# Causal softmax attention on one core: the scores as three fp32r products of high and low parts, with the split made by ScalarE and VectorE

## The chip, the cores and the metric

One Trainium2 chip, one core. The metric is device time in microseconds (us) of one execution of the whole program, the median of the runs shown. TensorE is called PE in the profile, VectorE DVE, ScalarE ACT, GpSimd POOL and the DMA-issuing engine SP; PEld are TensorE's weight loads. L982 is line 982 of the kernel before.

## What is computed

A stack of six layers on x of 2 batches x 1024 tokens x 128 features. Each layer normalises x, transforms it and adds the result back. The fifth, which the change touches, is causal attention with 16 heads of 64:

```python
qkv = einsum('bsm,qhdm->bqhsd', x, W_qkv)
qk_rot = qk * cos + rotate_half(qk) * sin          # the first 32 of the 64 features of q and k
scores = einsum('bhqd,bhkd->bhqk', Q, K)
scores = where(causal, -inf, scores) / sqrt(64)
attn = softmax(scores, axis=-1)
out = einsum('bhqk,bhkd->bhqd', attn, V)
return einsum('bsh,dh->bsd', out, W_o)
```

The other layers are a ternary feed-forward (twice), a decay attention, and a mixture of 17 experts (fourth and sixth layer). Everything is held in fp32.

## The kernel before

Every layer is a phase with one instruction stream per engine, written by hand; semaphores alone order the engines against each other, and each engine works strictly through its own stream. The attention phase (`softmax_attention_phase`, called in the program as layer4) goes over 8 pairs of heads; the two heads of a pair lie on partitions 0-63 and 64-127. For each pair it goes over 16 steps: for each of the 2 batches the 8 query tiles of 128 tokens in the order `ORDER = [7, 0, 6, 1, 5, 2, 4, 3]`. Eight steps of one pair and one batch are called a phase of the pair here (`PHASE = 8`), and there are 16 of them. In step n of a phase, with query tile i, the scores have 128(i+1) columns; steps 0, 2, 4, 6 are large (i of 4 and up), steps 1, 3, 5, 7 small.

What each engine does in a step, in the order of its stream:

- PE (`steps` of the tensor stream, L1041): `scores` of step n (L982, in pieces of at most 512 columns, the two heads in turn) with the causal mask added by small bf16 products (L987); `times_v` for the step three before (L1019, L1023); the transposes of the probabilities of the step two before, head 0 (`turn`, L1001); one job; the transposes of head 1.
- The jobs of a phase (`JOBS`) are, in steps 0 to 3, the projections of q and k for the next phase ("rope" units u = 0 to 3, L961), in steps 4 and 5 the projection of v (L965), in steps 6 and 7 the output projection (L1032). All of them share the one PSUM tile `projected`, so that each job waits until the one before has been copied out (`projection_copied`).
- DVE (`steps` at L1172): the row maxima of the scores (`row_max`, L1152 for a large step with one instruction per head, L1157 for a small one); in a small step, the copy-out of the job of the large step before (`take_job`, for a rope unit L1135 and L1136); the reciprocal of the row sums; copies of odd-numbered transposed blocks into `probT` (L1069); `scale_head` (L1166); and at the end of a small step its own job.
- ACT (L1098): the exponentials of head 0 and head 1 (L1092), copies of even-numbered transposed blocks (L1074, in a large step the first one between the two exponentials, the second one behind both), `copy_spread`, and in steps 4 and 5 `copy_v`.
- POOL (`rope`, L934): for each rope unit `by_sin *= sin` (L938), then `q or k = by_cos + by_sin` (L941), which ends with `rope_done`; PE waits for the four units of a phase at its first scores.

The buffers around the change: `by_cos` and `by_sin` have two places each, q and k are whole (both batches). A phase's units u = 0 and 1 are both copied out in step 1, u = 2 and 3 both in step 3.

Of the kernel before, what the change touches and what calls it, by code (L numbers as in the profile page):

```python
# [5 lines left out]
ALU = mybir.AluOpType  # L6
ACT = mybir.ActivationFunctionType
F32 = mybir.dt.float32
# [5 lines left out]
P = 128  # L14
D = 128
B = 2
# [767 lines left out]
def softmax_attention_phase(nc, s, d, tag):  # L784
# [21 lines left out]
    with ExitStack() as ctx:  # L806
# [7 lines left out]
            return ctx.enter_context(nc.psum_tensor(f"{tag}_{name}", shape, F32))  # L814

        w_in, w_out = sb("w_in", [P, 3, P]), sb("w_out", [P, D])
        q, k = sb("q", [P, B, T]), sb("k", [P, B, T])
        v = sb("v", [P, NT, P])
        by_cos, by_sin = sb("by_cos", [P, 2, 512]), sb("by_sin", [P, 2, 512])
        prob = sb("prob", [P, NPROB, 2, T])  # L820
# [7 lines left out]
        out = ps("out", [P, 2, P])  # L828
        qk_loaded, v_loaded, w_out_loaded = sem("qk_loaded"), sem("v_loaded"), sem("w_out_loaded")
        projection_copied, proj_done, v_done = sem("projection_copied"), sem("proj_done"), sem("v_done")  # L830
        rope_step, rope_done = sem("rope_step"), sem("rope_done")
        score_done, max_done, exp_done = sem("score_done"), sem("max_done"), sem("exp_done")
        inverse_done = sem("inverse_done")
        turned_done, copied, pv_done = sem("turned_done"), [sem("even_copied"), sem("odd_copied")], sem("pv_done")
# [1 line left out]
        EXP0, TURNED0, COPIED0, PV0, HEAD0 = 1, NQ, 1, 2, 1  # L836
        block = ctx.enter_context(nc.Block())
        OWN = (slice(0, DK), slice(DK, P))

        def large(n):  # L840
            return STEPS[n][1] >= 4
# [34 lines left out]
        def has_job(p, n):  # L876
            kind, number, phase = job_at(n)
            if p is None:
                return False
            if isinstance(p, int) and p == 0 and kind == "mix" and phase == 0:  # L880
                return False
            return not (isinstance(p, int) and p == PAIRS - 1 and kind != "mix" and phase == 1)

        def before_job(p, n):

# [41 lines left out]
        @block.gpsimd  # L927
        def _(pool):
            for semaphore, free_at in ((exp_done, EXP0), (turned_done, TURNED0), (copied[0], COPIED0), (copied[1], COPIED0),
                                       (pv_done, PV0), (head_copied, HEAD0)):  # L930
                pool.sem_inc(semaphore, free_at)
            pool.wait_ge(s.tables_loaded, 16)

            def rope(half, b, u, jobs):  # L934
                kk, kind = UNITS[u]
                at = slice(512 * kk, 512 * kk + 512)
                pool.wait_ge(projection_copied, jobs + 1)
                pool.tensor_tensor(by_sin[:, u % 2, :], by_sin[:, u % 2, :], s.rope[:, 2 * kind + 1, at], ALU.mult)\  # L938
                    .then_inc(rope_step, 1)
                pool.wait_ge(rope_step, half * NU + (u + 1))  # L940
                pool.tensor_tensor((q, k)[kind][:, b, at], by_cos[:, u % 2, :], by_sin[:, u % 2, :], ALU.add)\  # L941
                    .then_inc(rope_done, 1)

            def steps(p, before):
                for n in iterations(p):
                    if p is not None and has_job(p, n) and job_at(n)[0] == "rope":
                        _, u, phase = job_at(n)
                        rope(half_of(p, n), 1 - phase, u, before_job(p, n))
            for u in range(NU):
                rope(0, 0, u, u)  # L950
            pairs(pool, steps)

        @block.tensor
        def _(pe):
# [14 lines left out]
            def scores(p, n):  # L969
                b, i = STEPS[n]  # L970
                if n % PHASE == 0:
                    pe.wait_ge(rope_done, p * (2 * NU) + (b * NU + NU))
                if large(n):
                    pe.wait_ge(exp_done, p * (2 * N) + (2 * n + EXP0))
                else:
                    pe.wait_ge(exp_done, p * (2 * N) + (2 * n - 1 + EXP0))
                cols = P * (i + 1)
                for at in range(0, cols, 512):
                    upto = min(at + 512, cols)
                    for head in range(2):  # L980
                        base = score_at(n, head)
                        pe.matmul(score[:, base + at:base + upto], q[OWN[head], b, P * i:P * i + P], k[OWN[head], b, at:upto],  # L982
                                  start=True, stop=(upto < cols), skip_group_check=True)
                for part in range(2):
                    for head in range(2):
                        lo = score_at(n, head) + P * i + DK * part
                        mm = pe.matmul(score[:, lo:lo + P - DK * part], s.mask_l[OWN[head], part, :],  # L987
                                       s.mask_r[OWN[head], part, DK * part:P], start=False, stop=(part == 1),
                                       skip_group_check=True)
                        if part == 1:  # L990
                            mm.then_inc(score_done, 1)
# [80 lines left out]
        def _(act):  # L1072
# [8 lines left out]
            def copy_spread(p, n):  # L1081
                act.wait_ge(pv_done, p * N + (n + 1 + PV0))
                act.wait_ge(head_copied, p * N + (n + HEAD0))
                copy(spread[:, :], out[:, 1, :]).then_inc(spread_copied, 1)

            def exp(p, n, head):
                i, at = STEPS[n][1], score_at(n, head)
                act.wait_ge(max_done, p * (2 * N) + (2 * n + head + 1))
                if head == 0:
                    last = QUADS[(n - NPROB) % N][-1][0] + 1  # L1090
                    act.wait_ge(turned_done, p * NQ + (last + TURNED0 - (NQ if n < NPROB else 0)))
                act.activation(prob[:, n % NPROB, head, 0:P * (i + 1)], score[:, at:at + P * (i + 1)], ACT.Exp,  # L1092
                               bias=neg_max[:, n, head:head + 1], accum_out=total[:, n, head:head + 1]).then_inc(exp_done, 1)

            for g in range(NV):
                copy_v(0, 0, g)

            def steps(p, before):  # L1098
                for n in iterations(p):
# [11 lines left out]
                    if p is not None and large(n):  # L1111
                        exp(p, n, 1)
                    copy_quad(act, copy, turns, m_turn, evens[1:] if large(n) else evens)
                    if p is not None and has_job(p, n) and job_at(n)[0] == "v":
                        _, g, phase = job_at(n)
                        copy_v(half_of(p, n), 1 - phase, g)
# [4 lines left out]
        def _(dve):  # L1121
# [8 lines left out]
            def rope(half, u):  # L1130
                kk, kind = UNITS[u]
                dve.wait_ge(proj_done, half * NU + (u + 1))
                if not (isinstance(half, int) and half == 0 and u < 2):
                    dve.wait_ge(rope_done, half * NU + (u - 1))
                dve.tensor_tensor(by_cos[:, u % 2, :], projected[:, :], s.rope[:, 2 * kind, 512 * kk:512 * kk + 512], ALU.mult)  # L1135
                dve.stream_shuffle(by_sin[:, u % 2, :], projected[:, :], HALVES_SWAPPED).then_inc(projection_copied, 1)  # L1136

            def take_job(p, before, n):
                if has_job(p, n):
# [28 lines left out]
            dve.wait_ge(s.tables_loaded, 16)  # L1168
            for u in range(NU):
                rope(0, u)  # L1170

            def steps(p, before):  # L1172
                for n in iterations(p):
# [12 lines left out]
                    if m is not None:  # L1186
                        scale_head(pair, m)
                    copy_quad(dve, dve.tensor_copy, turns, m_turn, odds[1:])
                    if p is not None and not large(n):
                        take_job(p, before, n)  # L1190
                if p is None:
# [394 lines left out]
```

## Time and profile before

| | us |
|---|---|
| runs (3): lowest, median, highest | 1578.45, 1579.85, 1582.1 |
| the profiled execution's own time | 1577.93 |
| its span in the profile | 1576.2 |
| busy PE / PEld / DVE / ACT / POOL in the span | 1351.2 / 1039.9 / 851.8 / 665.2 / 300.2 |
| `scores` products, L982 (768 records) | 160.7 |
| exponentials, L1092 | 189.0 |
| transposes, L1001 | 177.1 |

The attention phase runs from about 660 to 1310 us of the span. The slices of the page show PE at 90% and more and a full granted clock from 700 to 1300 us; DVE stands at 0.6, ACT at 0.5 and POOL at 0.2 there. An fp32 matmul leaves two records, an fp32r matmul one. Records of one engine overlap by about 0.1 us where instructions follow each other directly, since the end of one includes its write-out.

### The profile page before, as it was taken

To read this page: it belongs to the slowest core of one execution; us is meant where nothing else is said; L and a number is where in the kernel's file an instruction comes from. 1 tells how busy PE (TensorE), PEld (TensorE's weight loads), DVE (VectorE), ACT (ScalarE), POOL (GpSimd) and SP (SyncE) were. 2 spreads that over 40 slices of the span, in tenths; PEclk is the share of its full clock that TensorE was granted. 3 is DMA by queue.
4 is the path that set the end of the run, shared out by engine and by line. 5 is a ranking of instruction groups with operands and counts; after the bars stand their busy time and mean duration, and the time that the engine had idled before them with its cause. 6 is when DMAs were issued, how large, how long until landed. Compare 5 with 4: busy or idle time off the path is not lost. (4 is left out here: it accounts for less than half of the span.)

```text
span 1576.2 us, 30662 instructions
## 1 busy us (share of the span) xinstructions
PE 1351.2 (86%) x10938; PEld 1039.9 (66%) x10938; DVE 851.8 (54%) x2133; ACT 665.2 (42%) x1380; POOL 300.2 (19%) x291
## 2 busy tenths in 40 slices
PE   3759368756799999589999999999999996899997
PEld 1634335426699999356666666666666665799996
DVE  5553758764633333556666666666666655533333
ACT  2324324341344444145555555555555554344443
POOL 0006344100211111132222222222222201011110
PEclk9869669778699999689999999999999998999999
DMA  4000000000000000000000000000000000000001
GB/s 131 0 1 0 1 1 2 1 0 1 14 21 20 20 20 20 7 6 1 6 3 5 2 5 2 5 2 5 2 5 2 1 3 14 9 26 20 20 20 34
DMA packets 14126, 18.10 MB, mean 11 GB/s; under 512 B 2032, under 2 KB 8560, under 8 KB 13936
## 3 DMA queue, kind: packets, MB, share of 16 engines
q1 hardware_dynamic: 14064, 17.27, 3.7%
q8 instruction: 39, 0.64, 0.2%
q14 instruction: 23, 0.19, 0.0%
HBM read 16.22 MB, written 1.05 MB: 11 GB/s over the span
## 5 line engine op out<-in xcount | busy, mean ns | idle before, releaser
L1092 ACT ACTIVATE layer_prob<-layer_score,layer_neg_max 128x1024 f32<-128x1024 f32 (+7 forms) x256 | 189.0, 741 | 278.1 <-DVE layer_neg_max L1152 160.2
L1360 ACT ACTIVATE layer_hidden<-layer_up,layer_weights 128x512 f32<-128x512 f32 x272 | 185.7, 687 | 242.5 <-PE layer_up L1299 242.1
L1442 DVE SCALAR_TENSOR_TENSOR layer_acc<-layer_down,layer_gates,layer_acc 128x128 f32<-128x128 f32 x512 | 144.3, 345 | 257.8 <-PE layer_down L1305 257.8
L1305 PEld LDWEIGHTS layer_down<-layer_weights,layer_hidden 128*128 128x128 f32 x2176 | 266.6, 193 | 19.5 <-issue 8.9
L1305 PE MATMUL layer_down<-layer_weights,layer_hidden 128*128 128x128 f32 x2176 | 267.8, 277 | 8.1 <-DVE layer_acc L1427 8.1
L1001 PE MATMUL layer_turned<-ident,layer_prob 128*128 128x128 f32 x1152 | 177.1, 281 | 19.4 <-ACT layer_probT L1074 18.5
L1069 DVE COPY layer_probT<-layer_turned 128x384 f32<-128x384 f32 (+1 forms) x192 | 93.4, 487 | 158.4 <-PE layer_turned L1001 157.3
L1001 PEld LDWEIGHTS layer_turned<-ident,layer_prob 128*128 128x128 f32 x1152 | 125.5, 141 | 81.0 <-issue 34.1
L938 POOL TENSOR_TENSOR layer_by_sin<-layer_by_sin,rope 128x512 f32<-128x512 f32 x64 | 81.4, 1271 | 467.3 <-DVE layer_by_sin L1136 467.3
L1019 PE MATMUL layer_out<-layer_probT,layer_v 128*64 128x128 f32 x2304 | 154.0, 278 | 12.1 <-ACT layer_probT L1074 7.7
L982 PE MATMUL layer_score<-layer_k,layer_q 64*128 64x512 f32 (+3 forms) x768 | 160.7, 523 | 2.0 <-ACT layer_prob L1092 2.0
L1152 DVE TENSOR_REDUCE layer_neg_max<-layer_score 128x1 f32<-128x1024 f32 (+3 forms) x128 | 124.7, 1016 | 32.0 <-PE layer_score L987 32.0
L1019 PEld LDWEIGHTS layer_out<-layer_probT,layer_v 128*64 128x64 f32 x2304 | 123.7, 136 | 24.1 <-ACT layer_probT L1074 7.5
L1297 PE MATMUL layer_up<-layer_n_hi,layer_w_hi 128*128 128x512 f32 x272 | 120.0, 441 | 0.0
L1074 ACT ACTIVATE layer_probT<-layer_turned 128x512 f32<-128x512 f32 (+1 forms) x192 | 105.0, 547 | 8.6 <-PE layer_turned L1001 8.2
L1299 PE MATMUL layer_up<-layer_n_hi,layer_w_lo 128*128 128x512 f32 x272 | 108.4, 398 | 0.0
L1298 PE MATMUL layer_up<-layer_n_lo,layer_w_hi 128*128 128x512 f32 x272 | 108.0, 397 | 0.0
L982 PEld LDWEIGHTS layer_score<-layer_k,layer_q 64*128 64x128 f32 x768 | 64.3, 188 | 61.2 <-issue 58.4
L1265 POOL TENSOR_TENSOR layer_w_hi<-layer_weights,layer_zeros 128x256 fp32r<-128x256 f32 x34 | 23.8, 700 | 372.5 <-DMA layer_weights<-in_experts 372.5
L961 PE MATMUL layer_projected<-xT,layer_w_in 128*128 128x512 f32 x128 | 70.3, 632 | 10.4 <-DVE layer_by_sin L1136 6.7
L748 DVE COPY_PREDICATED layer_chunk_score<-rest_holds,layer_chunk_rest 64x256 f32<-64x256 uint8 x128 | 56.6, 442 | 29.7 <-PE layer_chunk_rest L646 20.5
L1157 DVE TENSOR_REDUCE layer_neg_max<-layer_score 128x2 f32<-128x256 f32 (+1 forms) x64 | 52.8, 825 | 29.0 <-PE layer_score L987 27.0
(190 smaller groups left out, 1876.6 us busy)
## 6 DMA issues: line engine op xcount, KB each, us to landing
layer_weights<-in_experts SPq DMA_DIRECT2D x34, 257.0 KB, 2.7
rope<-in_rope SPq DMA_DIRECT2D x1, 2048.0 KB, 8.6
layer_w_in<-in_attn_in SPq DMA_DIRECT2D x8, 128.0 KB, 2.1
out<-x SPq DMA_DIRECT2D x1, 1024.0 KB, 5.1
layer_w_in<-in_attn_in SPq DMA_DIRECT2D x8, 64.0 KB, 1.8
layer_w_out<-in_attn_out SPq DMA_DIRECT2D x8, 64.0 KB, 1.7
maa_w<-in_maa_w SPq DMA_DIRECT2D x1, 320.0 KB, 7.8
mix_w<-in_mix_w SPq DMA_DIRECT2D x1, 320.0 KB, 7.8
```

The costliest lines, as they stand in the source:

```text
L982: pe.matmul(score[:, base + at:base + upto], q[OWN[head], b, P * i:P * i + P], k[OWN[head], b, at:upto], start=True, stop=(upto < cols), s ...
L1001: mm = pe.transpose(turned[:, z % 2, P * (kb - lo):P * (kb - lo) + P], prob[:, n % NPROB, head, P * kb:P * kb + P], s.ident[:, :])
L1019: pe.matmul(out[OWN[head], 0, :], v[:, TB * b + kb, OWN[head]], probT[:, n % NTURNED, head, P * kb:P * kb + P], start=(kb == 0), stop=(kb ...
L1074: return act.activation(out, in_, ACT.Copy)
L1092: act.activation(prob[:, n % NPROB, head, 0:P * (i + 1)], score[:, at:at + P * (i + 1)], ACT.Exp, bias=neg_max[:, n, head:head + 1], accum ...
L1152: dve.tensor_reduce(neg_max[:, n, head:head + 1], score[:, at:at + cols], AX_X, ALU.max, negate=True)\
L1297: pe.matmul(up[:, k % 2, m, :], w_hi[:, parity, cols], n_hi[:, k, :], start=True, stop=False)
L1298: pe.matmul(up[:, k % 2, m, :], w_hi[:, parity, cols], n_lo[:, k, :], start=False, stop=False)
L1299: pe.matmul(up[:, k % 2, m, :], w_lo[:, parity, cols], n_hi[:, k, :], start=False, stop=True)\
L1305: mm = pe.matmul(down[:, k % 2, P * j:P * j + P], hidden[:, k % 2, m, P * j:P * j + P], weights[:, parity, W2 + P * m:W2 + P * m + P], sta ...
L1360: act.activation(hidden[:, k % 2, m, :], up[:, k % 2, m, :], ACT.Gelu, bias=weights[:, parity, m:m + 1]).then_inc(gelu_done, 1)
L1442: add = dve.scalar_tensor_tensor(out=acc[:, t, :], in0=down[:, k % 2, P * j:P * j + P], scalar=gates[:, bass.ds(i * 2 + (1 + c // NC), 1), t],
```

## The change

q and k are no longer stored as fp32. POOL writes the rotated unit into a small buffer `roped` with two places. ACT copies it into `q_hi` or `k_hi` of type fp32r, which rounds it (`high_part`); DVE subtracts that from `roped` into `q_lo` or `k_lo`, also fp32r (`low_part`). `rope_done` now comes from DVE's subtract. The scores are the sum of three fp32r products in PSUM, q_hi k_hi + q_hi k_lo + q_lo k_hi, with the two heads in turn for each; q_lo k_lo is left out. Within a phase the split of unit u stands at the end of step u+2 on ACT (before `copy_v`) and on DVE (before the copy-out of the step's own job). The four units of the very first phase are split ahead of the steps.

```diff
-        q, k = sb("q", [P, B, T]), sb("k", [P, B, T])
+        q_hi, q_lo, k_hi, k_lo = (sb(name, [P, B, T], F32R) for name in ("q_hi", "q_lo", "k_hi", "k_lo"))
+        roped = sb("roped", [P, 2, 512])
...
+        PRODUCTS = [(number, head) for number in range(3) for head in range(2)]
+        SPLIT_LAG = 2
...
+        def split_at(p, n):
+            u = n % PHASE - SPLIT_LAG
+            return u if p is not None and 0 <= u < NU and has_job(p, n - SPLIT_LAG) else None
...
                 pool.wait_ge(rope_step, half * NU + (u + 1))
-                pool.tensor_tensor((q, k)[kind][:, b, at], by_cos[:, u % 2, :], by_sin[:, u % 2, :], ALU.add)\
-                    .then_inc(rope_done, 1)
+                if not (isinstance(half, int) and half == 0 and u < 2):
+                    pool.wait_ge(rope_done, half * NU + (u - 1))
+                pool.tensor_tensor(roped[:, u % 2, :], by_cos[:, u % 2, :], by_sin[:, u % 2, :], ALU.add)\
+                    .then_inc(roped_done, 1)
...
-                    for head in range(2):
+                    for number, head in PRODUCTS:
+                        left, right = ((q_hi, k_hi), (q_hi, k_lo), (q_lo, k_hi))[number]
                         base = score_at(n, head)
-                        pe.matmul(score[:, base + at:base + upto], q[OWN[head], b, P * i:P * i + P], k[OWN[head], b, at:upto],
-                                  start=True, stop=(upto < cols), skip_group_check=True)
+                        pe.matmul(score[:, base + at:base + upto], left[OWN[head], b, P * i:P * i + P],
+                                  right[OWN[head], b, at:upto], start=(number == 0), stop=(number == 2 and upto < cols),
+                                  skip_group_check=True)
...
+            def high_part(half, b, u):
+                act.wait_ge(roped_done, half * NU + (u + 1))
+                copy(part((q_hi, k_hi), b, u), roped[:, u % 2, :]).then_inc(high_done, 1)
...
+            for u in range(NU):
+                high_part(0, 0, u)
             for g in range(NV):
                 copy_v(0, 0, g)
...
                     copy_quad(act, copy, turns, m_turn, evens[1:] if large(n) else evens)
+                    u = split_at(p, n)
+                    if u is not None:
+                        high_part(half_of(p, n), 1 - n // PHASE, u)
...
                 if not (isinstance(half, int) and half == 0 and u < 2):
-                    dve.wait_ge(rope_done, half * NU + (u - 1))
+                    dve.wait_ge(roped_done, half * NU + (u - 1))
...
+            def low_part(half, b, u):
+                dve.wait_ge(high_done, half * NU + (u + 1))
+                dve.tensor_tensor(part((q_lo, k_lo), b, u), roped[:, u % 2, :], part((q_hi, k_hi), b, u).bitcast(F32),
+                                  ALU.subtract).then_inc(rope_done, 1)
...
             for u in range(NU):
                 rope(0, u)
+                if u:
+                    low_part(0, 0, u - 1)
+            low_part(0, 0, NU - 1)
...
                     copy_quad(dve, dve.tensor_copy, turns, m_turn, odds[1:])
+                    u = split_at(p, n)
+                    if u is not None:
+                        low_part(half_of(p, n), 1 - n // PHASE, u)
                     if p is not None and not large(n):
                         take_job(p, before, n)
```

The stream of DVE from the end of step 2 to the row maxima of step 4, before (L1069 copies a transposed block, L1157 and L1152 are row maxima, L1135 and L1136 copy a rope unit out of PSUM):

```order
L1069 COPY layer_probT<-layer_turned 128x512
L1157 TENSOR_REDUCE layer_neg_max<-layer_score 128x2
L1135 TENSOR_TENSOR layer_by_cos<-layer_projected,rope 128x512
L1136 STREAM_SHUFFLE layer_by_sin<-layer_projected 128x512
L1161 RECIPROCAL layer_inverse<-layer_total 128x2
L1069 COPY layer_probT<-layer_turned 128x128
L1166 TENSOR_TENSOR layer_headT<-layer_out,layer_spread 128x128
L1135 TENSOR_TENSOR layer_by_cos<-layer_projected,rope 128x512
L1136 STREAM_SHUFFLE layer_by_sin<-layer_projected 128x512
L1152 TENSOR_REDUCE layer_neg_max<-layer_score 128x1 x2
```

The same place in the changed kernel, whose lines have other numbers (L1165 is the subtract; L1085, L1187, L1160, L1161, L1191, L1196, L1182 are L1069, L1157, L1135, L1136, L1161, L1166, L1152 of before):

```order
L1085 COPY layer_probT<-layer_turned 128x512
L1165 TENSOR_TENSOR layer_q_lo<-layer_roped,layer_q_hi 128x512
L1187 TENSOR_REDUCE layer_neg_max<-layer_score 128x2
L1160 TENSOR_TENSOR layer_by_cos<-layer_projected,rope 128x512
L1161 STREAM_SHUFFLE layer_by_sin<-layer_projected 128x512
L1191 RECIPROCAL layer_inverse<-layer_total 128x2
L1085 COPY layer_probT<-layer_turned 128x128
L1196 TENSOR_TENSOR layer_headT<-layer_out,layer_spread 128x128
L1165 TENSOR_TENSOR layer_k_lo<-layer_roped,layer_k_hi 128x512
L1160 TENSOR_TENSOR layer_by_cos<-layer_projected,rope 128x512
L1161 STREAM_SHUFFLE layer_by_sin<-layer_projected 128x512
L1182 TENSOR_REDUCE layer_neg_max<-layer_score 128x1 x2
```

One subtract has come in ahead of the row maximum of step 3 and one ahead of the copy-out of unit 3 and so of the row maxima of step 4.

The stream of ACT in the same steps of the changed kernel, from the second exponential of step 2 (L1112 are exponentials, L1090 copies):

```order
L1112 ACTIVATE layer4_prob,layer4_total<-layer4_score,layer4_neg_max 128x896
L1090 ACTIVATE layer4_probT<-layer4_turned 128x512
L1090 ACTIVATE layer4_q_hi<-layer4_roped 128x512
L1112 ACTIVATE layer4_prob,layer4_total<-layer4_score,layer4_neg_max 128x256 x2
L1090 ACTIVATE layer4_spread<-layer4_out 128x128
L1090 ACTIVATE layer4_probT<-layer4_turned 128x128
L1090 ACTIVATE layer4_k_hi<-layer4_roped 128x512
L1112 ACTIVATE layer4_prob,layer4_total<-layer4_score,layer4_neg_max 128x768
```

The two rounding copies into q_hi and k_hi are new; each stands behind the last copy of a transposed block of its step.

## Rows read from the trace of the kernel before

**Rows 1.** Busy time by engine in a stretch of the attention (start:end, length, busy us).
```profile
1000.00:1100.00 100.00, 96.14 (x933) 69.24 (x930) 63.90 (x137) 51.11 (x134) 30.53 (x24) 1.00 0.01 4
```

**Rows 2.** Waits of PE from 700 to 1290 us: total, times, longest.
```profile
PE layer_turned L1001 <- ACT layer_probT L1074: 15.7, 32, 1.4
```

**Rows 3.** Timeline, PE: scores and masks, steps 7 and 0 (start, us, [idle before]).
```profile
991.66 1.99 PE L982 MATMUL layer_score<-layer_k,layer_q 64*128 64x512 f32 x8
993.48 0.25 PE L987 MATMUL layer_score<-mask_r,mask_l 64*128 64x128 bf16 x4
...
1026.61 1.13 PE L982 MATMUL layer_score<-layer_k,layer_q 64*128 64x512 f32 x4
1027.57 0.25 PE L987 MATMUL layer_score<-mask_r,mask_l 64*128 64x128 bf16 x4
...
1031.25 1.99 PE L982 MATMUL layer_score<-layer_k,layer_q 64*128 64x512 f32 x8
```

**Rows 4.** Timeline, PEld: weight loads inside the scores of a large step.
```profile
854.58 0.19 PEld L982 LDWEIGHTS layer_score<-layer_k,layer_q 64*128 64x128 f32 x2 [0.23 <-issue]
855.01 0.19 PEld L982 LDWEIGHTS layer_score<-layer_k,layer_q 64*128 64x128 f32 x2 [0.24 <-issue]
```

**Rows 5.** Timeline, PE: fp32r products of the expert layer, following each other directly.
```profile
1450.81 0.39 PE L1298 MATMUL layer_up<-layer_n_lo,layer_w_hi 128*128 128x512 f32 x1
...
1451.73 0.39 PE L1299 MATMUL layer_up<-layer_n_hi,layer_w_lo 128*128 128x512 f32 x1
```

**Rows 6.** The expert layer's own rounding and subtract, by line (ns min/median/max).
```profile
L1364 ACT ACTIVATE layer_n_hi<-xT x8: 613/614/630, 403.5 to 1331.7; 128x512 fp32r<-128x512 f32 x8
```
```profile
L1394 DVE TENSOR_TENSOR layer_n_lo<-xT,layer_n_hi x8: 684/685/691, 404.2 to 1332.6; 128x512 fp32r<-128x512 f32 x8
```

**Rows 7.** Timeline of all engines, end of step 2 to step 4 of one phase.
```profile
1007.99 0.61 ACT L1074 ACTIVATE layer_probT<-layer_turned 128x512 f32<-128x512 f32 x1
...
1008.96 0.69 DVE L1157 TENSOR_REDUCE layer_neg_max<-layer_score 128x2 f32<-128x512 f32 x1
...
1010.17 0.73 DVE L1136 STREAM_SHUFFLE layer_by_sin<-layer_projected 128x512 f32<-128x512 f32 x1
...
1010.98 1.26 POOL L938 TENSOR_TENSOR layer_by_sin<-layer_by_sin,rope 128x512 f32<-128x512 f32 x1 [3.98 <-DVE layer_by_sin L1136]
...
1011.27 1.02 PE L961 MATMUL layer_projected<-xT,layer_w_in 128*128 128x512 f32 x2
...
1012.13 0.27 PE L1001 MATMUL layer_turned<-ident,layer_prob 128*128 128x128 f32 x1
1012.33 1.26 POOL L941 TENSOR_TENSOR layer_q<-layer_by_cos,layer_by_sin 128x512 f32<-128x512 f32 x1
...
1012.74 0.28 DVE L1166 TENSOR_TENSOR layer_headT<-layer_out,layer_spread 128x128 f32<-128x128 f32 x1
1012.93 0.68 DVE L1135 TENSOR_TENSOR layer_by_cos<-layer_projected,rope 128x512 f32<-128x512 f32 x1
...
1014.16 1.81 DVE L1152 TENSOR_REDUCE layer_neg_max<-layer_score 128x1 f32<-128x768 f32 x2
...
1016.75 0.98 PE L1001 MATMUL layer_turned<-ident,layer_prob 128*128 128x128 f32 x7 [0.38 <-ACT layer_probT L1074]
```

**Rows 8.** Timeline, DVE and POOL in the decay attention: products with both operands in SBUF.
```profile
175.59 1.21 DVE L477 TENSOR_TENSOR layer_qb<-layer_qb,layer_r 128x1024 f32<-128x1024 f32 x1
176.05 2.96 POOL L456 TENSOR_TENSOR layer_kf<-layer_kf,layer_k 128x1024 f32<-128x1024 f32 x1 [3.93 <-ACT layer_kf L484]
176.73 3.37 DVE L477 TENSOR_TENSOR layer_qf<-layer_qf,layer_r 128x1024 f32<-128x1024 f32 x1
```

**Rows 9.** Timeline of all engines ahead of the first scores of the attention.
```profile
672.05 1.26 POOL L941 TENSOR_TENSOR layer_k<-layer_by_cos,layer_by_sin 128x512 f32<-128x512 f32 x1
672.86 0.60 ACT L1074 ACTIVATE layer_v<-layer_projected 128x512 f32<-128x512 f32 x1 [19.52 <-PE layer_projected L965]
...
675.58 2.93 PE L982 MATMUL layer_score<-layer_k,layer_q 64*128 64x512 f32 x8
```

More of the change, by code:

```diff
@@ L830, in softmax_attention_phase @@
         projection_copied, proj_done, v_done = sem("projection_copied"), sem("proj_done"), sem("v_done")
-        rope_step, rope_done = sem("rope_step"), sem("rope_done")
+        rope_step, roped_done, high_done, rope_done = sem("rope_step"), sem("roped_done"), sem("high_done"), sem("rope_done")
         score_done, max_done, exp_done = sem("score_done"), sem("max_done"), sem("exp_done")
@@ L882, in has_job, with part @@
             return not (isinstance(p, int) and p == PAIRS - 1 and kind != "mix" and phase == 1)
+        def split_at(p, n):
+            u = n % PHASE - SPLIT_LAG
+            return u if p is not None and 0 <= u < NU and has_job(p, n - SPLIT_LAG) else None
+        def part(parts, b, u):
+            kk, kind = UNITS[u]
+            return parts[kind][:, b, 512 * kk:512 * kk + 512]
         def before_job(p, n):
```

## The prediction, made before the changed kernel ran

> **What bounds the kernel now.** I read the busy slices first, then the busy time of a stretch, the waits of PE, and the timeline of one phase of a head pair (eight steps). In the attention PE is busy for 96 of 100 us, DVE for 64, ACT for 51 [rows 1]: PE is the bound, so matmul time that is saved there counts if nothing else takes its place. The waits show what is nearest to taking it. PE loses 15.7 us in 32 waits to one thing, the transposes of head 1, which want a PSUM bank that ACT copies out only behind the first exponential [rows 2]. That exponential follows DVE's row maximum, so in a large step a chain runs row maximum, exponential, copy, transposes, and it is already as long as PE's own work. Anything that makes a large step's row maximum later is paid by PE one for one. A phase lasts 1031.25 - 991.66 = 39.6 us [rows 3]; there are 16.
>
> **What PE saves.** Inside the old scores two weight loads, one per head, come every 0.43 us [rows 4]: both heads' 512 columns pass side by side, and an fp32 product takes two such passes, 0.86 us for a pair of heads. The expert layer's fp32r products of 512 columns follow each other by (1451.73 - 1450.81) / 4 = 0.23 us [rows 5]. If two heads again pass side by side, three products take 0.69: 0.17 saved per 512 columns. No row shows fp32r on half the partitions or on fewer columns. For narrow pieces I scale: 0.015 of each 0.23 as fixed (0.23 less half of 0.43), the rest by columns. 128 columns then save nothing, 256 save 0.06, 384 save 0.11. The other end is that a narrow product costs as much as a wide one, 0.23; it stays in the range.
>
> The Trainium skill (FP8 and Floating Point Precision, TensorE Precision Notes) counts true fp32 as four passes and the reduced form as one, so three products would take three quarters of 0.86, or 0.65; the trace has 0.23 [rows 5] where that asks 0.215, and by the rule the sum would be some 3 us lower.
>
> Where does it arrive? In step 0 whole, because there the row maximum waits for the scores alone: old scores 993.48 - 991.66 = 1.82 us [rows 3], new 0.34 less. In step 1 nothing: no saving, and PE waits for copies behind it. In steps 2 and 4 nothing: the row maxima of step 4 start in the row straight after DVE's copy-out of a rope unit, with no idle before them [rows 7], and step 2 has the same order, so DVE, not the scores, starts the chain. In step 3 nothing (a copy is waited for). In step 5: 0.11. In step 6 nothing, as a subtract comes ahead of its row maximum. In step 7, old scores 0.96 [rows 3], 0.17. Per phase that is **-0.62**, of -1.3 that PE would have.
>
> **What ACT and DVE pay.** The expert layer has the same two instructions: rounding 0.614 us on ACT, subtract 0.685 us on DVE [rows 6]. 64 each: 39 and 44 us more, on engines that are idle half and a third of the time. Most lies in idle time, but three places count.
>
> *Step 2 into step 3 (unit 0).* ACT rounds after its last copy, 1007.99 + 0.61 = 1008.6 [rows 7], so until 1009.1 (neighbours overlap by 0.1). DVE, which would start the row maximum of step 3 at 1008.96, stands at the subtract until 1009.8. Behind it the row maximum and the copy-out of unit 2 move by 0.8; the shuffle that ends at 1010.90 ends at 1011.70. PE's next projection wants that PSUM tile: it started at 1011.27 and can now start at about 1011.85. A new stall of 0.5 to 0.6.
>
> *End of step 3 (unit 1), ahead of step 4.* After `scale_head` (1012.74, moved by 0.6) DVE asks for the subtract at about 1013.5. POOL at that time adds unit 2: before, 1012.33 to 1013.60 [rows 7], moved with the shuffle by 0.8 to 1013.1 to 1014.4. Both hang on the same shuffle, so the overlap does not drift. What happens then is bounded by two cases. If they don't disturb each other, the subtract ends at 1014.2, and the copy-out of unit 3 (1012.93 before) starts 1.2 late. If they do, the decay layer gives the price: a DVE product of two SBUF tensors takes 1.21 us alone, and 3.37 when it is asked for behind a POOL product [rows 8]. It ends 1.09 after POOL's end, 176.05 + 2.96 = 179.01, so it waited for all of it. By that row the subtract ends 0.6 after 1014.4, at 1015.0, and the copy-out starts 2.0 late. I take this, since it is the same pair of engines with the same kind of operands. The row maxima of step 4 (1014.16) follow the copy-out directly, the chain carries it, and head 1's transposes (1016.75, already waiting 0.38) come **2.0 us later**, the stall of step 3 included.
>
> The Trainium skill (SBUF, State Buffer, Who interferes with whom) speaks against this placing: a DVE instruction with two SBUF inputs contends with a GpSimd instruction that reads SBUF, and whichever is issued first holds the shared port to its end. By it the copies out of PSUM stay free and the subtract alone is held, as the product is [rows 8]; without it the sum would be 12 us lower.
>
> *Steps 4 and 5 (units 2 and 3).* The subtract of unit 2 makes step 5's row maximum some 0.7 late, but PE still has that step's products with v, transposes and projection in hand; unit 3 fits before step 6's scores end. I count both at nothing; without that cover they cost up to 0.7 per phase, 10 us. POOL's new wait and PE's wait for `rope_done` at the next phase have steps to spare. DMA work is unchanged.
>
> **Ahead of the first step.** ACT now rounds four units before it copies v. POOL's fourth unit ends at 672.05 + 1.26 = 673.3 [rows 9]; with 0.6 for the rounding, the copy of v that started at 672.86 starts at 674.0 or later, and v's second projection and the scores (675.58) behind it move by at least 1.1. With subtracts holding up POOL, up to 1.7. I take +1.5.
>
> **The sum.** Per phase +2.0 - 0.62 = +1.38. 15 phases have rope units: +20.7. The last has none, and there every step keeps its saving: -1.3. With +1.5 ahead: **+20.9** on the profiled execution's 1577.93, giving 1598.8. That execution lies 1.9 under the median of the runs, 1579.85, so I forecast **1601**.
>
> **The rivals.**
> - *Faster: the split hides.* The place is DVE between the end of step 2 and the row maxima of step 4. DVE is idle for a third of the stretch; if rounding and subtract end inside such idle time, what is left is -0.72 per phase with step 6, times 15, -1.3, +1.5: -10.6, or 1569. It decides if the delay of step 4's row maxima falls below about 0.6 us instead of 2.0. For it: the low shares [rows 1]. Against it: DVE's idle time lies ahead of the copy, in waits for PE, and the subtract stands behind it in a strict order.
> - *The subtract is not held by POOL.* Then step 4 is 1.2 late: 0.8 times 15 less, 1589.
> - *It cancels*, with step 4 late by 0.6: 1580.
> - *Narrow fp32r pieces cost like wide ones.* 0.48 more for 128 columns in steps 1 and 6, 0.26 in 3, 0.05 in 5; half of it shows, 0.6 per phase: 1611.
> - *The heads' fp32r products do not pass side by side.* Then 512 columns take 1.38 instead of 0.86, and PE gets some 6 us per phase more: 1690 and up. Nothing in the trace speaks for it, as fp32 halves do pass side by side [rows 4].
>
> **The numbers.** Forecast 0.62, between 1592 and 1612 by its own bounds (steps 4 and 5, the start, narrow pieces). Not held 0.14; hidden 0.08; cancelled 0.06; narrow pieces 0.06; one behind the other 0.04. The range of 1578 to 1616 leaves out the hidden case, the last one and some tail. A measurement of this kernel can tell about 0.2%, 3.2 us, from no change. Faster by more 0.10, within it 0.07, slower 0.83.
>
> **What would show it.** Right: the subtract at the end of step 3 lasts about 1.5 us in its record beside POOL's sum, the other three 0.69; PE waits about 1.9 us ahead of head 1's transposes in step 4 and about 0.5 ahead of the fourth projection; the scores of step 0 take about 1.5 us; a phase takes about 41.0 us. Wrong: equal subtracts of 0.69 (not held), scores of 2.9 us in step 0 (not side by side), row maxima of step 4 that again start with the masks (hidden).

## The result and the profile after

The changed kernel takes 1637.36 us (median; 1632.88 to 1639.11), the one before 1580.97 in the same comparison: a ratio of 1.0347, 95% interval 1.031 to 1.0383. The direction was forecast, the size was not: +56 us instead of +21, and outside the range of 1578 to 1616.

I read the phases first. POOL multiplies unit 0 once per phase, so the distance between two such starts is a phase's length. The timeline of POOL in the changed kernel (start, us, [idle before]):

```profile
858.46 1.27 POOL L950 TENSOR_TENSOR layer_by_sin<-layer_by_sin,rope 128x512 f32<-128x512 f32 x1 [28.77 <-DVE layer_by_sin L1161]
...
899.38 1.27 POOL L950 TENSOR_TENSOR layer_by_sin<-layer_by_sin,rope 128x512 f32<-128x512 f32 x1 [22.12 <-DVE layer_by_sin L1161]
...
947.80 1.27 POOL L950 TENSOR_TENSOR layer_by_sin<-layer_by_sin,rope 128x512 f32<-128x512 f32 x1 [29.62 <-DVE layer_by_sin L1161]
...
988.72 1.27 POOL L950 TENSOR_TENSOR layer_by_sin<-layer_by_sin,rope 128x512 f32<-128x512 f32 x1 [22.12 <-DVE layer_by_sin L1161]
```

Most phases are of two kinds: 40.92 us (858.46 to 899.38), and 48.42 (899.38 to 947.80). The same starts in the kernel before lie 39.46 and 39.68 apart in turn, 39.57 on average. So an ordinary phase became 1.35 us longer, where 1.38 was forecast. But five phases are long ones: 47.57, 48.42, 47.40, 47.30 and 48.58, together 34.7 us above five ordinary ones. Two more last 42.48 and 42.42. PE's waits in the second of them are those of an ordinary phase, but its granted clock is 0.96 on average, and 0.89 in the first of them, where the ordinary phases have 1.00. The five are the ones in which TensorE's `Fori` loop over the six middle pairs returns to its start.

The waits of PE from 690 to 1360 us (total, times, longest):

```profile
PE layer_turned L1017 <- ACT layer_probT L1090: 32.7, 44, 1.4
PE layer_score L997 <- issue: 24.3, 10, 2.7
PE layer_projected L979 <- DVE layer_by_sin L1161: 7.1, 15, 0.5
PE layer_projected L975 <- DVE layer_by_sin L1161: 4.8, 15, 0.4
```

The first row answers to [rows 2] (15.7 us there; 18.5 from 690 us to the end of the attention): it is the chain that the forecast spoke of. The second row is new: 24.3 us in ten waits, two per return, released by "issue", which means that no other engine and no DMA of the kernel's data was waited for. The timeline of PE at one return shows where:

```profile
1021.09 0.49 PE L1017 MATMUL layer_turned<-ident,layer_prob 128*128 128x128 f32 x3
1024.14 0.79 PE L997 MATMUL layer_score<-layer_k_hi,layer_q_hi 64*128 64x512 f32 x2 [2.55 <-issue]
1027.11 0.80 PE L997 MATMUL layer_score<-layer_k_lo,layer_q_hi 64*128 64x512 f32 x2 [2.18 <-issue]
1027.49 0.84 PE L997 MATMUL layer_score<-layer_k_hi,layer_q_lo 64*128 64x512 f32 x2
1027.92 0.84 PE L997 MATMUL layer_score<-layer_k_hi,layer_q_hi 64*128 64x512 f32 x2
```

The first pair of products of the new iteration comes 2.55 us late, the second another 2.18. Behind them a pair of 512 columns takes 0.43 instead of 0.23 us. The busy time by stretch (start:end, length, PE, PEld, DVE, ACT, POOL, then the granted clock, DMA share, GB/s) shows why:

```profile
1023.00:1028.00 5.00, 1.69 (x7) 1.39 (x9) 0.06 (x1) 0.00 (x0) 0.00 (x0) 0.58 0.02 3
1028.00:1033.00 5.00, 4.95 (x36) 3.45 (x34) 2.62 (x4) 1.87 (x5) 0.00 (x0) 0.73 0.01 3
```

Once PE had stood idle, the granted clock fell towards its lower level, 1.2 of 2.4 GHz. So a return, with 4.6 to 5.2 us of waiting, costs 6.4 to 7.7. Finally the page's DMA queues. The row of the instruction queue (packets, MB, share), of the kernel before:

```profile
q8 instruction: 39, 0.64, 0.2%
```

and of the changed kernel:

```profile
q8 instruction: 85, 1.39, 0.4%
```

Before, no such packet starts between 835 and 1242 us, while the loop runs round; after, about nine per iteration do. So code is being fetched again in each iteration; that it is TensorE's, the first experiment shows.

### The profile page after: what moved, and what is told of

Read it like the earlier page. It is cut to its first block and busy times, and to the rows that moved or that the text cites. A ratio compares the mean times of both kernels' runs of the same rounds, so it can differ in the third digit from the quotient of the medians.

```text
span 1637.3 us, 31668 instructions
## 1 busy us (share of the span) xinstructions
PE 1363.5 (83%) x11322; PEld 1081.8 (66%) x11322; DVE 904.2 (55%) x2197; ACT 695.3 (42%) x1444; POOL 301.9 (18%) x291
## 3 DMA queue, kind: packets, MB, share of 16 engines
q8 instruction: 85, 1.39, 0.4%
## 5 line engine op out<-in xcount | busy, mean ns | idle before, releaser
L1112 ACT ACTIVATE layer_prob<-layer_score,layer_neg_max 128x1024 f32<-128x1024 f32 (+7 forms) x256 | 189.3, 742 | 318.7 <-DVE layer_neg_max L1182 210.6
L1085 DVE COPY layer_probT<-layer_turned 128x384 f32<-128x384 f32 (+1 forms) x192 | 93.4, 486 | 150.3 <-PE layer_turned L1017 149.5
L1035 PE MATMUL layer_out<-layer_probT,layer_v 128*64 128x128 f32 x2304 | 157.8, 282 | 11.7 <-ACT layer_probT L1090 5.0
L1182 DVE TENSOR_REDUCE layer_neg_max<-layer_score 128x1 f32<-128x1024 f32 (+3 forms) x128 | 124.5, 1014 | 45.8 <-PE layer_score L1003 45.8
L1035 PEld LDWEIGHTS layer_out<-layer_probT,layer_v 128*64 128x64 f32 x2304 | 127.1, 139 | 24.0 <-ACT layer_probT L1090 10.3
L1090 ACT ACTIVATE layer_probT<-layer_turned 128x512 f32<-128x512 f32 (+1 forms) x192 | 105.2, 548 | 9.0 <-PE layer_turned L1017 8.7
L997 PE MATMUL layer_score<-layer_k_hi,layer_q_hi 64*128 64x512 f32 (+3 forms) x384 | 82.9, 422 | 14.1 <-issue 12.5
L955 POOL TENSOR_TENSOR layer_roped<-layer_by_cos,layer_by_sin 128x512 f32<-128x512 f32 x64 | 82.3, 1285 | 6.0 <-POOL layer_by_sin L950 1.9
L997 PE MATMUL layer_score<-layer_k_lo,layer_q_hi 64*128 64x512 f32 (+3 forms) x384 | 72.4, 364 | 11.8 <-issue 11.8
```

Of the source, the lines that this page charges most:

```text
L997: pe.matmul(score[:, base + at:base + upto], left[OWN[head], b, P * i:P * i + P], right[OWN[head], b, at:upto], start=(number == 0), stop= ...
L1035: pe.matmul(out[OWN[head], 0, :], v[:, TB * b + kb, OWN[head]], probT[:, n % NTURNED, head, P * kb:P * kb + P], start=(kb == 0), stop=(kb ...
L1090: return act.activation(out, in_, ACT.Copy)
L1182: dve.tensor_reduce(neg_max[:, n, head:head + 1], score[:, at:at + cols], AX_X, ALU.max, negate=True)\
```

## Experiments

All times are medians. "Phase" is the distance of two POOL starts as above.

**1. TensorE's loop written out.**

```diff
-            with eng.Fori(1, PAIRS - 1) as p:
-                steps(p, p - 1)
+            for p in range(1, PAIRS - 1):
+                steps(p, p - 1)
```

> The changed kernel, with the loop over six pairs of heads written out for TensorE alone; the other engines keep theirs, and every instruction that computes stays as it is. Theory (code): the two stalls of about 2.4 us and the halved clock behind them, once at each of the five returns to the loop's start, come from TensorE having to load its own code again, since the loop's body has grown. Then they vanish, all phases with rope units last about 40.8 us, and the time falls by 5 x 6.9 = 35 us, to about 1602 (1597 to 1607), which leaves the forecast's own terms. Rival 1 (waits or fp32r): the stalls come from the split's semaphores or from the fp32r products after the turn of the pair; then they stay, at 1637. Rival 2 (code is loaded anyway): straight code has to be fetched as well and stalls elsewhere, 1615 to 1637.

1603.37 us. The waits of PE on "issue" at the scores are gone. Another row of 15 waits now carries that name:

```profile
PE layer_out L1039 <- issue: 5.8, 15, 0.4
```

These waits are not new. In experiment 5 below, where the loop is kept and nothing stalls, the products with v wait just as often and as long at the same place, mostly under the name of ACT; the name alone proves nothing:

```profile
PE layer_out L1035 <- ACT layer_probT L1092: 5.4, 13, 0.6
PE layer_out L1035 <- issue: 1.2, 3, 0.4
```

From the second pair on, the phases last about 41.1 us, 0.2 more than the ordinary ones of the changed kernel. These 0.2 lie in four steps, in PE's waits for ACT's copies; why straight code makes them longer stays open. So the loss of 35 us hangs on the return to the loop's start. Without it the time is within 3 us of the forecast.

**2. The loop of the kernel before, made longer.**

```diff
-                for at in range(0, cols, 512):
-                    upto = min(at + 512, cols)
+                for at in range(0, cols, 256):
+                    upto = min(at + 256, cols)
```

> The kernel before, with fp32 scores and without any split, whose score products are cut into pieces of at most 256 columns instead of 512. The same sums are computed; TensorE's loop body gets 32 more products, each of them two weight loads and two matmuls, so 128 more instructions (the change added 96). Theory (code): phases without a return to the loop's start last about as long as before (up to 0.6 us more for the cuts), the five with one last 6 to 8 us longer, with two idle times of over 2 us that nothing in the profile releases; +30 to +50 us, 1610 to 1630. Rival (fp32r or the split makes the stalls): no such idle times, +0 to +10 us.

1579.50 us, ratio 1.0002 (0.9989 to 1.0015): nothing. My theory in this form fell. TensorE's loop body, counted in the built programs with its separate waits, has 1604 instructions before, 1700 after the change, and 1732 here, and the longest of the three has no stall. Length alone is not it.

**3. The split alone.**

```diff
-                    for number, head in PRODUCTS:
-                        left, right = ((q_hi, k_hi), (q_hi, k_lo), (q_lo, k_hi))[number]
...
+                    for head in range(2):
+                        pe.matmul(score[:, base + at:base + upto], q_hi[OWN[head], b, P * i:P * i + P].bitcast(F32),
+                                  k_hi[OWN[head], b, at:upto].bitcast(F32), start=True, stop=(upto < cols),
+                                  skip_group_check=True)
```

> The changed kernel with its whole split on ScalarE and VectorE, but TensorE forms one fp32 product of the high parts, as many instructions as before; the low parts are computed and left out of the scores. Theory (code): no idle times at the returns to the loop's start, since the body has its old length; what remains is the split alone, 15 x 2.0 + 1.5 = +31 us, about 1611 (1603 to 1616). Rival (the split makes the stalls): 6 to 8 us more at each of five returns, about 1645.

1609.28 us, no stalls at the returns, 39 packets of instructions. Phases last 41.50, 1.93 more than before: the split's price of 2.0 per phase, with the old scores.

**4. The products alone.**

```diff
-                        left, right = ((q_hi, k_hi), (q_hi, k_lo), (q_lo, k_hi))[number]
+                        left, right = ((q_hi, k_hi), (q_hi, k_hi), (q_hi, k_hi))[number]
...
-                pool.tensor_tensor(roped[:, u % 2, :], by_cos[:, u % 2, :], by_sin[:, u % 2, :], ALU.add)\
+                pool.tensor_tensor(part((q_hi, k_hi), b, u), by_cos[:, u % 2, :], by_sin[:, u % 2, :], ALU.add)\
```

> No split: GpSimd writes its sum directly as fp32r, ScalarE and VectorE do nothing new, and TensorE, written out as in the first experiment, forms the product of the high parts three times (the scores are three times the rounded product; the low parts are left out). Shows what three fp32r products save by themselves. By the forecast's terms 0.7 to 1.3 us per phase, 16 phases: -11 to -21 us, 1558 to 1568. Rival (narrow fp32r pieces cost like wide ones): -2 to -8, about 1573. Rival (the stalls at the loop's start are fp32r's): above 1590 in spite of the written-out loop.

1571.72 us, less gain than expected. Phases last 39.23 on average, 0.34 less than before. I had left out what the written-out loop costs. It is 0.2 in experiment 1, and 0.30 here if this kernel is set beside experiment 7 (38.93), which has the same products in a loop and its split off the path. The products then save 0.64 per phase; with 0.2 it would be 0.54.

**5 and 6. The same two loops, started elsewhere.** If length does not decide, the place may. Packets of the instruction queue are 1.39 MB / 85 = 16 KB each; the Trainium skill (Runtime: NRT & Kernel Launch, Instruction fetch mechanics) says that code is refilled in blocks of 16 KiB, 256 instructions, that TensorE's memory for it holds 2048, and that a taken branch whose target lies outside the current window of two blocks forces a fetch before execution goes on. This case does not bear out a window of two: the body of the kernel before has 1604 instructions and goes round without one packet from 835 to 1242 us. A body of 1700 touches 7 blocks or 8, depending on where it starts. Tiny products that nobody reads, two instructions each, shift it: 31 of them in the changed kernel (5), 40 in the kernel before (6).

```diff
+            for _ in range(31):
+                pe.matmul(out[:, 0, 0:16], s.mask_l[OWN[0], 0, :], s.mask_r[OWN[0], 0, 0:16], start=True, stop=True)
             for u in range(NU):
                 project(0, 0, "rope", u, u, 0)
```

> The changed kernel, with its loop, and 31 tiny products (64x16, bf16) ahead of TensorE's first projection of the attention, whose result nobody reads. The loop's body stays at 1700 instructions; it only starts 62 instructions later. The padded body of 1732 instructions ran without stalls, so length alone is not the cause. Theory (place): code comes in blocks of 256 instructions, and a body is kept if it touches 7 blocks and fetched again if it touches 8; the changed body now touches 8, and shifted by 62 it touches 7. Then the stalls go without any change in the loop: about 1600 (1594 to 1605). Rival (place does not matter, something else in the changed loop makes the stalls): 1637.

> The kernel before, untouched in its loop, with 40 of the same tiny products ahead of the first projection: its body of 1604 instructions starts 80 instructions later. Theory (place): it then touches 8 blocks of 256 instead of 7, and the two stalls per return to the loop's start appear in a kernel that has neither fp32r scores nor a split: +30 to +45 us, 1610 to 1625, with some 40 more packets of instructions. Rival (place does not matter): 1579 to 1584.

The changed kernel, with 62 more instructions ahead of an unchanged loop: 1602.49 us, 40 packets, and no wait on "issue" at the scores. Its phases last 40.93, as the ordinary ones did (but for one of 42.25, with a granted clock of 0.96). Its page:

```profile
q8 instruction: 40, 0.66, 0.2%
```

The kernel before, with 80 more: 1599.15 us, ratio 1.0114 (1.0091 to 1.0137), 75 packets, and stalls in a kernel that has neither fp32r scores nor a split. PE's timeline at its first return:

```profile
837.43 0.49 PE L1001 MATMUL layer_turned<-ident,layer_prob 128*128 128x128 f32 x3
841.97 2.78 PE L982 MATMUL layer_score<-layer_k,layer_q 64*128 64x512 f32 x8 [4.05 <-issue]
```

The sign was as expected, the size smaller (+20, not +30 to +45): four of the five returns stall, and their phases last 4.1 to 5.3 us more than the average of before. The last return is free, and no packet starts between 1174 and 1262 us. Why that one is spared stays open.

**7 and 8. The subtracts moved.** DVE does the subtracts of units 0 to 2 in step 5 and of unit 3 in step 7, behind the reciprocals, where it waits for transposes and POOL is done; `roped` has four places. Kernel 7 is shifted as in experiment 5. Experiment 8 leaves unit 0 at the end of step 2 (its tables are {5: (1, 2), 7: (3,)} and {2: (0,)}) and has TensorE's loop written out.

```diff
-        roped = sb("roped", [P, 2, 512])
+        roped = sb("roped", [P, NU, 512])
...
-                if not (isinstance(half, int) and half == 0 and u < 2):
-                    pool.wait_ge(rope_done, half * NU + (u - 1))
+                if not (isinstance(half, int) and half == 0):
+                    pool.wait_ge(rope_done, half * NU + (u - NU + 1))
...
+        LOW_AFTER_INVERT, LOW_AT_END = {5: (0, 1, 2), 7: (3,)}, {}
...
                         invert(done, last)
+                    for u in lows_at(p, n, LOW_AFTER_INVERT):
+                        low_part(half_of(p, n), 1 - n // PHASE, u)
```

> The shifted kernel with its subtracts moved to where VectorE waits for the transposes and GpSimd rests: units 0, 1 and 2 in step 5 behind the reciprocals, unit 3 in step 7 behind the reciprocals; the rotated units get four places instead of two. ScalarE rounds where it did. Theory (the delay of step 4's row maxima is what the split costs): no subtract stands ahead of step 3's or step 4's row maxima and none beside a GpSimd sum, all of them last 0.69 us, phases take about 39.0 us, and the time is 1563 to 1573, below the kernel before. Rival (the loss is fp32r's or ScalarE's rounding): 1595 to 1602 as without the move. If the loop's place does not matter, 35 us come on top of either.

> As the seventh experiment, but the subtract of unit 0 stays at the end of step 2, and TensorE's loop is written out as in the first experiment instead of shifted. The forecast put 0.8 of the 2.0 us on unit 0 and 1.2 on unit 1, by way of the row maxima of step 4. If they add up so, a phase takes about 0.8 us more than with everything moved and 1.2 us less than in the first experiment, about 1585 (1580 to 1590). Rival (unit 0's delay is absorbed ahead of step 4, only unit 1 counts): 1572 to 1577. Rival (unit 0's delay alone makes the chain late): 1597 to 1603.

Experiment 7: 1571.63 us, ratio 0.9956 (0.9939 to 0.9973), faster than both kernels, if only by 0.4% beside the one before. DVE's timeline in step 5, from the row maximum on:

```profile
977.09 0.96 DVE L1194 TENSOR_REDUCE layer_neg_max<-layer_score 128x2 f32<-128x768 f32 x1 [0.36 <-PE layer_score L1008]
977.97 0.15 DVE L1198 RECIPROCAL layer_inverse<-layer_total 128x2 f32<-128x2 f32 x1
978.04 0.67 DVE L1172 TENSOR_TENSOR layer_q_lo<-layer_roped,layer_q_hi 128x512 fp32r<-128x512 f32 x1
978.63 0.68 DVE L1172 TENSOR_TENSOR layer_k_lo<-layer_roped,layer_k_hi 128x512 fp32r<-128x512 f32 x1
979.23 0.68 DVE L1172 TENSOR_TENSOR layer_q_lo<-layer_roped,layer_q_hi 128x512 fp32r<-128x512 f32 x1
980.46 0.42 DVE L1092 COPY layer_probT<-layer_turned 128x256 f32<-128x256 f32 x1 [0.55 <-PE layer_turned L1022]
```

Three subtracts lie back to back, each 0.68, and DVE still waits 0.55 for PE behind them. POOL's starts of unit 0 in the same kernel:

```profile
919.57 1.27 POOL L955 TENSOR_TENSOR layer_by_sin<-layer_by_sin,rope 128x512 f32<-128x512 f32 x1 [22.08 <-DVE layer_by_sin L1168]
...
958.51 1.28 POOL L955 TENSOR_TENSOR layer_by_sin<-layer_by_sin,rope 128x512 f32<-128x512 f32 x1 [22.07 <-DVE layer_by_sin L1168]
```

A phase lasts 38.94 us. In experiment 8 (1582.91 us) it lasts 39.82:

```profile
919.96 1.28 POOL L959 TENSOR_TENSOR layer_by_sin<-layer_by_sin,rope 128x512 f32<-128x512 f32 x1 [22.31 <-DVE layer_by_sin L1170]
959.77 1.28 POOL L959 TENSOR_TENSOR layer_by_sin<-layer_by_sin,rope 128x512 f32<-128x512 f32 x1 [22.31 <-DVE layer_by_sin L1170]
```

Experiment 4 is written out too and has no split: beside it unit 0 costs 39.82 - 39.23 = 0.59 us. Moving units 1, 2 and 3 away gains 41.12 - 39.82 = 1.30. With the loop kept, all four cost 40.93 - 38.93 = 2.00. PE's first scores of steps 3, 4 and 5 show where. Experiment 5:

```profile
1022.35 0.38 PE L997 MATMUL layer_score<-layer_k_hi,layer_q_hi 64*128 64x256 f32 x2
...
1027.23 0.49 PE L997 MATMUL layer_score<-layer_k_hi,layer_q_hi 64*128 64x512 f32 x2
...
1033.93 0.44 PE L997 MATMUL layer_score<-layer_k_hi,layer_q_hi 64*128 64x384 f32 x2
```

and experiment 7:

```profile
1044.31 0.39 PE L1002 MATMUL layer_score<-layer_k_hi,layer_q_hi 64*128 64x256 f32 x2
...
1048.60 0.50 PE L1002 MATMUL layer_score<-layer_k_hi,layer_q_hi 64*128 64x512 f32 x2
...
1053.93 0.45 PE L1002 MATMUL layer_score<-layer_k_hi,layer_q_hi 64*128 64x384 f32 x2
```

Step 3 takes 4.88 instead of 4.29, step 4 6.70 instead of 5.33. Each of the other six steps differs by 0.04 at most. In experiment 8 step 3 keeps its 4.88 and step 4 falls to 5.39.

**9. A longer shift.** 82 of the tiny products instead of 31, nothing else.

> As the fifth experiment, but with 82 of the tiny products instead of 31 ahead of the first projection, so that the same loop of 1700 instructions starts 164 later than in the changed kernel instead of 62. Theory (place, in blocks of 256): from the shifts that cured and that hurt, the body's start lies 0.88 to 1.0 of a block in for the changed kernel, so 0.12 to 0.24 with 62 more (7 blocks) and 0.52 to 0.64 with 164 more, which makes 8 blocks: the stalls come back, 20 to 40 us above the fifth experiment, 1622 to 1642. Rival (any shift of this kind, or the tiny products themselves, cures): 1600 to 1606.

1618.97 us, 86 packets. The stalls are back, five of them, where experiment 5 has none:

```profile
PE layer_score L997 <- issue: 12.8, 5, 2.7
```

They come once per return, not twice, and a return costs 2.8 to 4.8 us more than an ordinary phase (19.2 in all), so the time is 3 us under the expected range. Here the waiting and the clock come apart. The phases of the second and the third return (PE, PEld, DVE, ACT, POOL, then the granted clock):

```profile
895.39:940.12 44.73, 38.76 (x395) 29.68 (x393) 28.31 (x58) 22.26 (x58) 10.19 (x8) 0.96 0.01 2
981.05:1024.77 43.72, 37.42 (x395) 28.87 (x393) 28.32 (x58) 22.27 (x58) 10.20 (x9) 1.00 0.01 2
```

The third keeps its full clock and costs 2.80 us for a wait of 2.74; the second loses clock and costs 3.81 for a wait of 2.40. PE's timeline at the first return:

```profile
841.96 0.49 PE L1017 MATMUL layer_turned<-ident,layer_prob 128*128 128x128 f32 x3
844.99 0.79 PE L997 MATMUL layer_score<-layer_k_hi,layer_q_hi 64*128 64x512 f32 x2 [2.54 <-issue]
845.58 0.63 PE L997 MATMUL layer_score<-layer_k_lo,layer_q_hi 64*128 64x512 f32 x2
```

The start of the same body decides, and not in one direction: shifted by 0 two stalls per return, by 62 none, by 164 one. The Trainium skill's figure of 2048 instructions alone would keep all these bodies of 1604 to 1732; the measured places decide, and they agree with one being kept where it touches seven blocks and fetched again where it touches eight. One unknown start fits them all: if the body of the kernel before begins 128 to 159 instructions into a block, the lengths and the instructions added ahead (96 by the change, 128 in experiment 2) put it and experiments 2, 5 and 7 on seven blocks, and the changed kernel and experiments 6 and 9 on eight. That is a fit; no row shows where a block begins. Two stalls fit a start close to a block's end: a few instructions further the next block is missing too. That last step is argued from the order of the rows, not shown.

## Why the prediction missed

**The step that failed** is in "What ACT and DVE pay", where it says "DMA work is unchanged", and with it the sum: it priced TensorE's new products by their passing time alone. Three products for one also put 96 more instructions into the loop's body and as many ahead of it. The longer body, at its new start, had to fetch code at each return: 34.7 us, a term that neither the sum nor any rival had. With it, 1598.8 + 34.7 = 1633.5, beside the 1639.1 that the profiled execution took. Of the 5.6 left, 1.6 had already gone by ahead of the attention (POOL's first start is at 661.71 instead of 660.07), and 3.1 are the two phases of 42.4 with their lower clock; about 1 is left. That experiments 1 and 5 come within 3 us of 1601 is not luck alone, as the steps below show:

- *What PE saves, -0.62 per phase.* Held, in size and in place. With nothing of the split on the path, phases fall from 39.57 to 38.93, by 0.64 (experiment 7). With the split in place (experiment 5) step 0 is 0.31 shorter than before, step 5 0.11, step 6 0.04, step 7 0.14, where 0.34, 0.11, nothing and 0.17 were forecast; steps 1 and 2 keep their length. One small term missed without showing: the narrow scores of step 1 take 0.39 instead of 0.33, where the scaling had them equal. The heads' fp32r products do pass side by side; PE's scores of step 0 take 892.76 - 891.26 = 1.50 us, as forecast, with 0.23 for each pair of heads:

```profile
891.26 0.50 PE L997 MATMUL layer_score<-layer_k_hi,layer_q_hi 64*128 64x512 f32 x2
891.60 0.39 PE L997 MATMUL layer_score<-layer_k_lo,layer_q_hi 64*128 64x512 f32 x2
891.83 0.39 PE L997 MATMUL layer_score<-layer_k_hi,layer_q_lo 64*128 64x512 f32 x2
...
892.76 0.26 PE L1003 MATMUL layer_score<-mask_r,mask_l 64*128 64x128 bf16 x4
```

- *Units 0 and 1, 2.0 together.* Held. The forecast had a stall of 0.5 to 0.6 in step 3 and the rest of the 2.0 in step 4; measured are 0.59 and 1.37. Experiment 8's expectation divided them as 0.8 and 1.2 instead, and by that unit 0 came out too small (0.59) and unit 1 too large (1.30 with units 2 and 3). The timeline of all engines in steps 3 and 4 of the changed kernel answers to [rows 7]:

```profile
997.77 0.69 DVE L1165 TENSOR_TENSOR layer_q_lo<-layer_roped,layer_q_hi 128x512 fp32r<-128x512 f32 x1 [0.32 <-ACT layer_q_hi L1090]
...
1000.36 1.12 PE L975 MATMUL layer_projected<-xT,layer_w_in 128*128 128x512 f32 x2 [0.32 <-DVE layer_by_sin L1161]
...
1001.74 1.28 POOL L955 TENSOR_TENSOR layer_roped<-layer_by_cos,layer_by_sin 128x512 f32<-128x512 f32 x1
...
1002.13 1.45 DVE L1165 TENSOR_TENSOR layer_k_lo<-layer_roped,layer_k_hi 128x512 fp32r<-128x512 f32 x1
...
1004.73 1.80 DVE L1182 TENSOR_REDUCE layer_neg_max<-layer_score 128x1 f32<-128x768 f32 x2
1004.90 1.27 POOL L950 TENSOR_TENSOR layer_by_sin<-layer_by_sin,rope 128x512 f32<-128x512 f32 x1 [1.87 <-DVE layer_by_sin L1161]
1004.97 1.13 PE L979 MATMUL layer_projected<-layer_w_in,xT 128*128 128x128 f32 x8 [0.52 <-DVE layer_by_sin L1161]
...
1007.31 0.98 PE L1017 MATMUL layer_turned<-ident,layer_prob 128*128 128x128 f32 x7 [1.21 <-ACT layer_probT L1090]
```

  The subtract asked for beside POOL's sum lasts 1.45 and ends 1003.58 - 1003.02 = 0.56 after it; the forecast had 0.6 and 1.5. Moved away from POOL it lasts 0.68. The row maxima, which read PSUM, stand beside POOL's product and keep their 1.80 [rows 7: 1.81]. The rule of the Trainium skill (SBUF, State Buffer, Who interferes with whom), by which a DVE instruction with two SBUF inputs contends with GpSimd's reads, agrees with the 1.45 beside POOL and the 0.68 away from it.
- *Where PE waits.* Partly missed. I had put 1.9 us ahead of head 1's transposes and 0.5 to 0.6 ahead of the fourth projection. PE waits 1.21 and 0.32 there, and 0.52 at a place that I had not named: the first projection of v (L979), which wants the same PSUM tile after unit 3's late copy-out. The transposes already waited 0.38 before, so they grew by 0.83; with the 0.52 that makes 1.35 of step 4's 1.37.
- *Units 2 and 3 at nothing.* Held: their subtracts stand at the ends of steps 4 and 5, and in steps 5 to 7 experiment 5 takes at most 0.04 more than experiment 7.
- *Ahead of the first step, +1.5.* The distance of the first two POOL starts grew from 23.69 to 25.05, by 1.36.

## What to carry to other kernels

When a change alters the number of instructions in a hardware loop or ahead of it, look at the instruction packets and at idle time released by "issue" behind the return, before blaming the change's own work; moving the loop's start by some tens of instructions, or writing the loop out, settles it cheaply. A DVE product of two SBUF tensors belongs where POOL rests and where DVE waits for others, off the chain that ends in a large step's row maxima: that placement was worth 2.0 us per phase. Both measures together turned a change that loses 56 us into one that gains 8 by the medians.

## What was not expected of the hardware

- 80 instructions ahead of an untouched loop cost the kernel before 20 us.
- One stall behind a return lasts 2.2 to 2.7 us in the changed kernel and experiment 9, and 2.6 to 4.05 in experiment 6. The granted clock behind it falls (0.58, then 0.73, over two stretches of 5 us), and a return of the changed kernel costs 1.6 to 3.0 us more than its waiting (7.50 for 4.55 at most).
- Straight code is not free either: 0.2 to 0.3 us per phase, from a cause that stays open.
